# Cross attention of a fused decoder layer: negated maxima kept in SBUF and added by a second matmul, values of four heads issued together

### What does this kernel compute?

```python
q = query.reshape(N, Q, HEADS, HEAD_DIM)
k = key.reshape(N, K, HEADS, HEAD_DIM)
v = values.reshape(N, K, HEADS, HEAD_DIM)
energy = jnp.einsum('nqhd,nkhd->nhqk', q, k)
energy = jnp.where(mask == 0, jnp.float32(-1e+20), energy)
attn = jax.nn.softmax(energy / jnp.sqrt(jnp.float32(EMB)), axis=-1)
out = jnp.einsum('nhqk,nkhd->nqhd', attn, v).reshape(N, Q, EMB)
...
x = _layernorm(x + _L0_xattn_ref(x, ctx_1024, ctx_1024, mask_Bx1x1xS2_ik0, L0_xattn_W_out), axis=-1)
```

### What does the change do?

In the cross attention alone, the negated maxima are transposed in four pieces, so that they land as 8 rows (high and low part of four heads) by 512 queries, and ScalarE copies them into SBUF memory of tiles that are no longer used. No DMA carries them to Q. The shifted scores of a head are the matmul of before without the two rows, followed into the same PSUM bank by a second matmul with 8 x 77 weights of zeros and ones, which picks the head's two rows. GpSimd builds these weights once. The values of all four heads of the previous unit are issued together after chunk 1; its transpose goes from the middle to the last chunk, VectorE's normalisation to the end of its slot, and ScalarE's two copies change places accordingly. The sums are the same.

```diff
--- before.py
+++ after.py
@@ -240,6 +240,8 @@
         xparts = sb("xparts", [P, PARTS, S], BF16)
         x2h = sb("x2h", [P, B, S], BF16)
         x2l = sb("x2l", [P, B, S], BF16)
+        head_rows = crest[0:2 * G, 0:G * SK // 2].bitcast(BF16).rearrange("p (g k) -> p g k", g=G)
+        max_rows = [t[0:2 * G, 0:S // 2].bitcast(BF16) for t in (mask_diff, ctxz)]
         iota8 = sb("iota8", [P, E])
         iota8_i = sb("iota8_i", [P, E], I32)
         logits = sb("logits", [P, QT, E])
@@ -321,6 +323,7 @@
         oT = ps("oT", [P, 512])
         mT = ps("mT", [P, 512])
         mT_bf = mT[0:2 * G * QT, 0:P // 2].bitcast(BF16)
+        mT_rows = mT[0:2 * G, 0:S // 2].bitcast(BF16)
         tb = ps("tb", [P, 512])
 
         loaded_x, loaded_k, loaded_q, loaded, down_loaded, const_0, consts, rows_set = (
@@ -348,6 +351,7 @@
         route_consts, chosen_s, ranked, pair_s, pairs_ready, row_hi, row_lo, rows_ready, rows_free, x_scattered, pads_stored = (
             sem(n) for n in ("route_consts", "chosen_s", "ranked", "pair_s", "pairs_ready", "row_hi", "row_lo",
                              "rows_ready", "rows_free", "x_scattered", "pads_stored"))
+        heads_set = sem("heads_set")
         table_s, tiles_known = sem("table_s"), sem("tiles_known")
         row_in = [sem(f"row_in{n}") for n in range(ROW_BUFS)]
         t_xT_ready, t_xT_out, t_gu_ready, t_silu_s, t_hid_s, t_hT_ready, t_hT_out, t_y_ready, t_y_out = (
@@ -430,7 +434,7 @@
                             sp.dma_start(q_rows[n + (B - 1)].rearrange("v (d p) (g t) -> p (v d) g t", p=PARTS, t=S)[p],
                                          xparts[:, p, :]).then_inc(x_stored, 16)
                     maxed = Unit(it, k - 2, kind)
-                    if maxed.exists:
+                    if maxed.exists and not maxed.cross:
                         sp.wait_ge(mT_out, maxed.count(1, 1))
                         sp.dma_start(Q[MAX_ROW:MAX_ROW + 2, maxed.k, :, :].rearrange("p g (i t) -> p (g i) t", i=QT),
                                      maxT[:, maxed.off % 2, :]).then_inc(max_in[maxed.k], 16)
@@ -542,18 +546,28 @@
             def max_transpose(u):
                 pe.wait_ge(m_split, u.count(1, 1))
                 wait(pe, mT_out, u.count(1))
+                if u.cross:
+                    rows_of = max_parts[:, u.off % 2, :, :].rearrange("p a (g i) -> p i (a g)", i=QT)
+                    for i in range(QT):
+                        last = nc.tensor.transpose(mT_rows[:, i * P:(i + 1) * P], rows_of[:, i, :], ident_bf[:, :])
+                    last.then_inc(mT_ready, 1)
+                    return
                 nc.tensor.transpose(mT_bf, max_parts[:, u.off % 2, :, :].rearrange("p a n -> p (a n)"),
                                     ident_bf[:, :]).then_inc(mT_ready, 1)
 
             def shifted(u, c):
 
-                if c == 0:
+                if c == 0 and u.cross:
+                    pe.wait_ge(heads_set, 1)
+                    pe.wait_ge(mT_out, u.count(1, 1))
+                elif c == 0:
                     pe.wait_ge(max_in[u.k], u.turn(16))
                 bank = st[u.bank(c)]
                 wait(pe, p_ready, u.chunks(c - 1))
                 if u.cross:
-                    last = nc.tensor.matmul(bank[0:SK, :], K[0:ALL_ROWS, u.k, c * SK:(c + 1) * SK],
-                                            Q[0:ALL_ROWS, u.k, c, :], start=True, stop=True)
+                    nc.tensor.matmul(bank[0:SK, :], K[0:ROWS + 1, u.k, c * SK:(c + 1) * SK],
+                                     Q[0:ROWS + 1, u.k, c, :], start=True, stop=False)
+                    last = nc.tensor.matmul(bank[0:SK, :], head_rows[:, c, :], max_rows[u.off % 2][:, :], start=False, stop=True)
                 else:
                     j, heads, _ = SELF_T[c]
                     w = S - j * P
@@ -645,14 +659,17 @@
                         scores(new, c)
                     if c < n_now:
                         shifted(now, c)
-                    if c == 0 and old.exists:
+                    if c == 0 and old.exists and not old.cross:
                         values(old, 2)
                         values(old, 3)
-                    if c == min(2, steps - 3) and maxed.exists:
+                    if c == (1 if now.cross else 2) and maxed.exists:
                         max_transpose(maxed)
+                    if c == 1 and old.exists and old.cross:
+                        for g in range(G):
+                            values(old, g)
                     if c == 1 and k == 3 and tail.exists:
                         attn_transpose(tail.n, tail.cross)
-                    if c == mid and old.exists:
+                    if c == (steps - 1 if old.cross else mid) and old.exists:
                         out_transpose(old)
                     if c == mid + 1 and k == 3 and tail.exists:
                         project(tail.n, tail.cross)
@@ -668,9 +685,6 @@
                     if n_now == SELF_N and c == 7:
                         values(now, 0)
                 if n_now == SELF_N:
-                    values(now, 1)
-                elif n_now:
-                    values(now, 0)
                     values(now, 1)
 
             for it in (0, 1):
@@ -886,16 +900,19 @@
                     if c == 1 and k == 1 and last_tail.exists and not last_tail.cross:
                         act.wait_ge(xrest_s, n + 1)
                         nc.scalar.copy(xparts[:, 1, :], xrest[:, :]).then_inc(xmid, 1)
-                    if c == (0 if now.cross else 1) and old.exists:
+                    if c == (1 if now.cross else min(3, steps - 2)) and maxed.exists:
+                        act.wait_ge(mT_ready, maxed.count(1, 1))
+                        two = maxed.back(2)
+                        if two.exists and not maxed.cross:
+                            act.wait_ge(max_in[two.k], two.turn(16))
+                        if maxed.cross:
+                            nc.scalar.copy(max_rows[maxed.off % 2], mT_rows).then_inc(mT_out, 1)
+                        else:
+                            nc.scalar.copy(maxT[:, maxed.off % 2, :], mT_bf).then_inc(mT_out, 1)
+                    if c == (1 if old.cross or not now.cross else 0) and old.exists:
                         act.wait_ge(pv_done, old.count(1, 1))
                         wait(act, oT_ready, old.count(1))
                         nc.scalar.copy(o_sb[:, :], ov[:, :]).then_inc(o_out, 1)
-                    if c == min(3, steps - 2) and maxed.exists:
-                        act.wait_ge(mT_ready, maxed.count(1, 1))
-                        two = maxed.back(2)
-                        if two.exists:
-                            act.wait_ge(max_in[two.k], two.turn(16))
-                        nc.scalar.copy(maxT[:, maxed.off % 2, :], mT_bf).then_inc(mT_out, 1)
                     if c == 2 and k == 3 and tail.exists:
                         act.wait_ge(aT_ready, tail.n)
                         nc.scalar.copy(attnT[:, :], tb[:, :]).then_inc(aT_out, 1)
@@ -1225,7 +1242,7 @@
                         nc.vector.tensor_reduce(to, of, AX_X, ALU.max, negate=True).then_inc(s_used, 1)
                     if c == 1 and k == 0 and last_tail.exists:
                         normalize(n)
-                    if c == mid and old.exists:
+                    if c == mid and old.exists and not old.cross:
                         norm(old)
                     if c == steps - 1 and k == 0 and last_tail.exists and not last_tail.cross:
                         dve.wait_ge(xhi, n)
@@ -1239,6 +1256,8 @@
                     nc.vector.tensor_copy(hi, flat).then_inc(m_hi, 1)
                     dve.wait_ge(m_hi, new.count(1, 1))
                     nc.vector.tensor_tensor(lo, flat, hi, ALU.subtract).then_inc(m_split, 1)
+                if old.exists and old.cross:
+                    norm(old)
                 if k == 3 and tail.exists:
                     residual(tail.n, tail.batch)
                 if last_tail.exists and last_tail.cross:
@@ -1511,6 +1530,13 @@
             with pool.Fori(2, B) as it:
                 for k in range(BODY):
                     slot(it, k, False, False)
+
+            pool.wait_ge(ctx_ready, 1)
+            pool.memset(head_rows[:, :, :], 0.0).then_inc(const_0, 1)
+            for a in range(2):
+                pool.wait_ge(const_0, 10 + a)
+                pool.affine_select(out=head_rows[:, :, :], in_=head_rows[:, :, :], compare_op=ALU.not_equal, fill=1.0, base=-a * G,
+                                   pattern=[[-1, G], [0, SK]], channel_multiplier=1).then_inc((const_0, heads_set)[a], 1)
             for it in (B, B + 1):
                 for k in range(BODY):
                     slot(it, k)
```

### Where does the old version spend its time?

One profiled execution on the slowest core, in us unless ns is written; L12 is line 12 of the kernel. 1 busy time (PEld: TensorE's weight loads), 2 busy tenths in 40 slices (PEclk: granted clock), 3 DMA queues, 4 the chain that ended last, 5 costly groups with the idle time before them and its releaser, 6 DMA issues.

```text
span 502.0 us, 9934 instructions
## 1 busy us (share of the span) xinstructions
PE 411.3 (82%) x2812; PEld 229.0 (46%) x2828; DVE 278.2 (55%) x808; ACT 248.4 (49%) x510; POOL 181.9 (36%) x285
## 2 busy tenths in 40 slices
PE   4488999987998999897969999867886999999700
PEld 1323344443454545333424454414544787887500
DVE  2486778887778777523724746623663333443242
ACT  1102577763665765653623736544430565655413
POOL 2623445643323233320201244350561244444434
PEclk9756999995999999667955959875797899999955
DMA  5551134420230120225442222100011222221152
GB/s 184 175 173 62 38 108 133 152 62 20 53 109 30 30 62 29 63 56 140 114 91 55 57 62 64 49 22 3 27 42 50 53 62 63 58 63 47 33 172 84
DMA packets 35761, 37.04 MB, mean 74 GB/s; under 512 B 10001, under 2 KB 29601, under 8 KB 35601
## 3 DMA queue, kind: packets, MB, share of 16 engines
q1 hardware_dynamic: 25868, 24.30, 16.6%
q10 hardware_dynamic: 7589, 7.65, 5.4%
q0 software_dynamic: 2272, 4.69, 2.8%
HBM read 24.56 MB, written 11.77 MB: 72 GB/s over the span
## 4 chain that ended last, share of the span: by engine, by line
PE 53%; DVE 13%; POOL 9%; issue 9%; DMA 6%; ACT 5%; SPq 2%; another core or an unknown queue 1%; ACTq 0%; POOLq 0%; DVEq 0%
PE ov L581 7%; PE sc L535 6%; DVE neg_max L1225 6%; POOL x_sorted L1470 6%; PE st L561 5%; PE mT L763 5%; PE ov L574 5%; PE sc L748 4%; PE st L748 4%; PE oT L591 3%; DMA Q<-maxT 2%; ACT probs L865 2%; PE st L555 2%; PE tb L610 2%; PE sc L529 2%
## 5 line engine op out<-in xcount | busy, mean ns | idle before, releaser
L1225 DVE TENSOR_REDUCE neg_max<-sc 128x1 f32<-128x384 f32 (+4 forms) x240 | 137.3, 596 | 78.5 <-PE sc L529 38.8
L865 ACT ACTIVATE probs<-st 128x512 f32<-128x512 f32 (+1 forms) x176 | 94.0, 560 | 70.5 <-PE st L561 68.3
L535 PE MATMUL sc<-K,Q 72*128 72x128 bf16 (+3 forms) x256 | 70.0, 328 | 18.3 <-DVE neg_max L1225 9.8
L1426 POOL TENSOR_SCALAR_AFFINE_SELECT probs<-probs 128x512 f32<-128x512 f32 x64 | 40.8, 638 | 99.3 <-ACT probs L865 97.8
L561 PE MATMUL st<-Q,K 75*128 75x512 bf16 (+3 forms) x256 | 68.5, 322 | 5.2 <-ACT probs L865 3.2
L860 ACT ACTIVATE probs<-st 77x512 f32<-77x512 f32 x64 | 37.6, 593 | 44.6 <-PE st L555 44.1
L1527 POOL DMA_INDIRECT y_pairs<-probs,t_at x39 | 37.3, 956 | 60.6 <-ACT probs L975 59.3
L535 PEld LDWEIGHTS sc<-K,Q 72*128 72x128 bf16 x256 | 21.6, 101 | 63.6 <-DVE neg_max L1225 45.7
L581 PE MATMUL ov<-probs,v_unit 128*32 128x128 f32 (+3 forms) x512 | 48.2, 474 | 0.0
L1470 POOL DMA_INDIRECT x_sorted<-early,pair_row x32 | 31.6, 989 | 31.0 <-issue 19.2
L574 PE MATMUL ov<-probs,v_unit 77*32 77x512 f32 x128 | 42.2, 763 | 0.0
(11 more groups left out here) (221 smaller groups left out, 669.7 us busy)
## 6 DMA issues: line engine op xcount, KB each, us to landing
Q<-q_rows SPq DMA_DIRECT2D x32, 288.0 KB
early<-x_sorted SPq DMA_DIRECT2D x39, 65.0 KB, 1.9
probs<-y_pairs SPq DMA_DIRECT2D x8, 256.0 KB, 5.1
q_rows<-xparts SPq DMA_DIRECT2D x12, 128.0 KB, 2.5
early<-in_w_gate ACTq DMA_DIRECT2D x2, 748.0 KB, 5.3
early<-in_w_up ACTq DMA_DIRECT2D x2, 748.0 KB, 4.5
k_rows<-parts SPq DMA_DIRECT2D x3, 384.0 KB, 2.9
K<-k_rows SPq DMA_DIRECT2D x16, 72.0 KB
```

What stands on the lines that cost most here:

```text
L535: nc.tensor.matmul(bank[:, n * w:(n + 1) * w], Q[0:ROWS, u.k, g, i * P:(i + 1) * P], K[0:ROWS, u.k, 0:w], start=(n == 0), stop=False, skip ...
L865: nc.scalar.activation(probs[:, u.off % 2, a:a + w], bank[:, 0:w], ACT.Exp, scale=float(HD) ** -0.5).then_inc(p_ready, 1)
L1225: nc.vector.tensor_reduce(to, of, AX_X, ALU.max, negate=True).then_inc(s_used, 1)
L1426: pool.affine_select(out=diag, in_=diag, compare_op=ALU.is_ge, fill=0.0, base=0, pattern=[[0, G], [1, P]], channel_multiplier=-1).then_inc ...
```

### How fast was the old version?

| | before |
|---|---|
| median of 3 runs | 507.52 us (501.85 to 509.98) |
| profiled execution | 503.88 us, span 502.0 us |
| TensorE matmul busy | 411.3 us (82%) |
| TensorE weight load busy | 229.0 us (46%) |
| VectorE busy | 278.2 us (55%) |
| ScalarE busy | 248.4 us (49%) |
| GpSimd busy | 181.9 us (36%) |
| mean granted TensorE clock | 0.837 |

### Faster or slower?

Run time went up by 5.2%.

The change makes the kernel slower: 528.9 us median of four runs (523.87 to 530.33) against 504.69 us (499.25 to 509.98) beside it, a ratio of 1.0515 with a 95% interval of 1.0437 to 1.0593. The profiled execution took 530.33 us with a span of 528.5 us and a mean granted clock of 0.775 (0.837 before). Executions of one kernel differ by up to 5% here, the longer ones mostly at a lower mean clock, so where a median rests on executions more than 1.5% above the fastest one, the fastest is given beside it.

A forecast was written before the change was run, and what follows sets the result against it. The prediction took TensorE to bound the kernel in the sixteen cross attention units, nearly always busy apart from gaps. Its terms, -5 +1 +2 -3, made 5 us less than 507.5: 502.5 us, range 494 to 511.

The forecast's parts named there:

- matmul work nearly cancels, plus 1 us: Cross attention matmuls: cheaper values spare 16 us, second matmuls add 14 us, small transposes 3 us; net about plus 1 us.
- shorter gaps may save some half-clock stretches, minus 3 us: TensorE in cross attention: shorter idle gaps may save some stretches at half clock, worth perhaps 3 us in the mean.
- strongest counter-argument: Cross attention: late normalisation delays scores and scatter, key wait stays, added matmuls fall into half-clock stretches; about 513 us.
- Four heads' values overlap: Cross attention values: four heads writing to different output rows overlap, sparing about 1 us per unit, 16 us.
- The waits for maxima and keys: TensorE's idle time in cross attention: maxima transfer wait removed, part of the key wait goes too; minus 5 us.
- The 2 us for the late normalisation: End of VectorE's slot: routing, row scatter and later score maxima start up to 1 us later per batch; plus 2 us.

### Why was the prediction wrong?

The forecast was a small gain, 502.5 us; the kernel took 528.9 us beside 504.69 us, above the range of 494 to 511 us and on the other side.

**Main cause.** The negated maxima are added by a matmul that uses 8 of the array's 128 rows, 64 times in the cross attention stage. With it TensorE's granted clock stays mostly at its half level, and its weights are loaded in the open, that is, only when the matmul ahead has passed. The same kernel with this matmul made 128 rows deep by rows of zeros, the sums unchanged, took 490.2 us: 38.7 us less, and 2.8% under the kernel before (ratio 0.9718), where the changed kernel had a ratio of 1.0515. The mean clock in the stage was 0.75 before, 0.55 with 8 rows, 0.63 with 32, 0.70 with 64 and 0.84 with 128. How the 38.7 us divide between the clock and the loads was not measured.

**Step that failed: "matmul work nearly cancels, plus 1 us".** The second matmul was priced at the 0.22 us of a streaming 512-column matmul, four per unit (one batch and four heads), 0.9 us. That price holds only where the next weights are loaded behind the running matmul. With 8, 32 or 64 rows the pair of matmuls took about 0.65 us at full clock, 0.33 us of it the second one's: 1.3 us per unit. With 128 rows the pair took 0.44 us. At half clock the changed kernel shows it as 0.55 and 0.58 us from one start to the next:

```profile
251.49 0.44 PE L533 MATMUL sc<-K,Q 73*128 73x77 bf16 x4
251.73 0.63 PE L568 MATMUL st<-Q,K 73*77 73x512 bf16 x1
252.28 0.64 PE L570 MATMUL st<-ctxz,crest 8*77 8x512 bf16 x1
252.86 0.44 PE L533 MATMUL sc<-K,Q 73*128 73x77 bf16 x4
...
260.14 0.44 PE L533 MATMUL sc<-K,Q 73*128 73x77 bf16 x4
```

From 251.49 to 260.14 is one slot (the work of one unit) of the changed kernel: 8.65 us, of which the four second matmuls take 2.3 us from start to start. A slot of the kernel before at half clock, from one chunk 1 to the next, is 265.88 - 258.01 = 7.87 us:

```profile
258.01 0.44 PE L529 MATMUL sc<-K,Q 73*128 73x77 bf16 x4
...
265.88 0.44 PE L529 MATMUL sc<-K,Q 73*128 73x77 bf16 x4
```

Both are busy throughout. So at one and the same clock, the half one, the change costs 0.8 us per unit, 12 us in sixteen, where 1 us was forecast.

The Trainium skill, "TensorE: Matmul & The Clock Gate", section "The mechanism", says under "What overlaps and what doesn't" that a weight load overlaps running matmuls only when the row groups differ; a little higher it also lets a load into the background weight buffer go ahead of them. By the first rule the 128-row load would have waited, and the trace does not agree: with rows of zeros it began at 252.87 together with a 73-row matmul on the same rows, while the loads of 8, 32 and 64 rows waited. The measurement decides.

**Step that failed: "shorter gaps may save some half-clock stretches, minus 3 us".** The forecast tied the clock to idle gaps. The gaps did shrink, 17.8 to 3.5 us in the stage, and the clock fell further, at 243.3 us with no gap ahead. The prediction's strongest counter-argument did have the added matmuls fall into half-clock stretches, but at about 513 us in all. A slot at full clock took 4.9 us in the kernel with 32 rows, which exposes its loads in the same way (239.21 to 245.02 less the 0.92 us of a projection), against 8.65 us at half clock with 8. By this reckoning the term has the larger part of the loss: the clock took back all that the waits gave. The split is an estimate, not measured apart: the stage is 27.8 us longer, of which 12 from work at the same clock, minus 14.3 us of idle time, which leaves 30 us for more time at half clock.

The Trainium skill, "TensorE: Matmul & The Clock Gate", section "What's actually happening", has the clock follow how busy TensorE has been, with activity releasing it. By the profile's busy time alone the trace does not agree: 4.00 of 4.00 us busy at a clock of 0.50, over and over. The kernels with 8 to 128 rows in the second matmul show that its rows count as well: a stage clock of 0.55 with 8 and of 0.70 with 64, both with their loads exposed.

**Steps that held.** Four heads' values overlap: their time fell from 42.2 to 30.6 us even at the lower clock, and the new order alone, in the kernel before, took 13.6 us of busy time out of the stage. It shortened the kernel by less, to 498.4 from 506.4 us (ratio 0.9896), since its clock was 0.68 instead of 0.75 and its idle time grew from 17.8 to 26 us. The waits for maxima and keys, forecast to shrink by 5 us with the transfer gone, went from 9.2 to 0.7 us; a slower TensorE also leaves the loads more time, but with 128 rows, at a clock above that of the kernel before, they were 2.5 us as well, all for the keys. The 2 us for the late normalisation were not tried alone. With the new order alone, of which it is a part, the wait for the layer norm grew from 5.2 to 11.0 us, so the term may have been too small.

**What stays open.** Without the second matmul at all the clock was 0.65, below the 0.75 before, and the kernel took 491.8 us; with the new order alone the clock was 0.68. So something besides the 8-row matmuls lowers it. It may be the rest of the mixture, 73 to 77 rows, output strips of 32 columns and the four 8-column transposes, or the longer waits for the layer norm (11.0 us with the new order alone, 5.2 us before); none of them was tried alone.

### What carries over to other kernels?

Price a small matmul by its columns only if its shape lets the next weight load hide and if it fills the array; before adding many of few rows to a TensorE-bound stage, compare one version padded with rows of zeros to full height, which here cost no streaming time (0.38 us for a matmul with 128 rows, 0.41 us with 8, at full clock). When TensorE is busy throughout and slow, look at the granted clock and at the rows of the matmuls before looking for waits. And an idle gap that a change removes is worth nothing if the clock falls in its place, or if the next wait, here that for the layer norm, takes it over.

### What was not expected of the hardware?

- The granted clock can stay at its half level through long stretches of unbroken matmul work: 0.50 in every window of 4 us from 244 to 312 us of the changed kernel, and again from 320 to 376 us.
- With rows of zeros it is higher: 0.55 in the stage with 8 rows, 0.63 with 32, 0.70 with 64, 0.84 with 128, in single profiled executions, at the same number of columns.
- A 128-row weight load hides behind a 73-row matmul (0.22 us from start to start), one of 8, 32 or 64 rows does not (0.31 us), and the load after it does not either (0.33 to 0.34 us). A load of 32 columns behind a 75-row matmul does not hide either (0.31 us, against 0.21 us for one of 128 x 128).
